# Output rows scattered by POOL in chunks, and up products that read x3T at an address held in a PE register

**Trace summary.** The page is one execution under the profiler, slowest core; times in us unless marked ns, Lnnn a source line. Parts: engine busy times, 40 slices in busy tenths (PEclk is TensorE's granted clock), DMA queues, the critical chain, the costliest instruction groups (busy, mean ns, idle before and its releaser), DMA issues.

```text
span 548.1 us, 12741 instructions
## 1 busy us (share of the span) xinstructions
PE 490.1 (89%) x4267; PEld 394.0 (72%) x4267; DVE 396.3 (72%) x1102; ACT 323.1 (59%) x710; POOL 306.6 (56%) x416
## 2 busy tenths in 40 slices
PE   4899999999999676699999999999999999999992
PEld 3788888888887454476877777777677777777781
DVE  2277587687686776577877977887887887788673
ACT  3664675675662133457667668657757756756553
POOL 6844364264374122066576576676676667567562
PEclk9799999999999788889999999999999999999997
DMA  5610000000000000000000000000000000000001
GB/s 151 145 32 2 22 21 4 21 22 3 3 2 4 0 1 2 0 2 0 2 1 1 20 1 1 21 1 2 19 2 1 21 0 2 20 1 20 1 0 39
DMA packets 15062, 8.37 MB, mean 15 GB/s; under 512 B 1587, under 2 KB 14998, under 8 KB 14998
## 3 DMA queue, kind: packets, MB, share of 16 engines
q1 hardware_dynamic: 14998, 7.56, 5.2%
HBM read 5.46 MB, written 2.10 MB: 14 GB/s over the span
## 4 chain that ended last, share of the span: by engine, by line
PE 48%; DVE 18%; issue 13%; POOL 10%; ACT 9%; POOLq 1%; DVEq 0%; DMA 0%; SPq 0%; ACTq 0%
PE bank L1464 7%; PE bank0to L1537 5%; POOL hid_lo L956 4%; PE bank L1554 4%; PE bank0to L1468 4%; PE bank L1468 4%; PE bank L1579 4%; PE bank0to L1470 4%; PE bank L1470 4%; PE bank L1469 4%; PE bank0to L1469 4%; ACT x L578 3%; POOL rstd L915 3%; ACT hid_hi L681 2%; DVE cell L1265 2%
## 5 line engine op out<-in xcount | busy, mean ns | idle before, releaser
L956 POOL TENSOR_TENSOR hid_lo<-hid,hid_hi 128x512 fp32r<-128x512 f32 (+1 forms) x111 | 143.7, 1295 | 100.7 <-ACT hid_hi L681 97.6
L1387 DVE TENSOR_TENSOR gu<-bank0to,w_bc 128x512 f32<-128x512 f32 x88 | 60.7, 689 | 36.1 <-PE bank0to L1470 34.3
L1468 PE MATMUL bank0to<-x3T_hi,w_hi 128*128 128x512 f32 (+1 forms) x192 | 79.6, 415 | 1.6 <-DVE x3T_lo L1317 1.6
L1470 PE MATMUL bank0to<-x3T_hi,w_lo 128*128 128x512 f32 (+1 forms) x192 | 76.7, 400 | 0.0
L1469 PE MATMUL bank0to<-x3T_lo,w_hi 128*128 128x512 f32 (+1 forms) x192 | 76.7, 399 | 0.0
L681 ACT ACTIVATE hid_hi<-hid 128x512 fp32r<-128x512 f32 (+1 forms) x112 | 69.8, 624 | 5.0 <-DVE hid L1395 4.6
L1054 DVE TENSOR_TENSOR scores<-bank0to,causal_half 128x768 f32<-128x768 f32 x32 | 30.6, 956 | 40.7 <-PE bank0to L1537 40.6
L1391 DVE TENSOR_TENSOR hid<-gu,bank0to 128x512 f32<-128x512 f32 x64 | 44.0, 688 | 19.1 <-ACT bank0to L670 17.4
L670 ACT ACTIVATE bank0to<-bank0to 128x512 f32<-128x512 f32 x64 | 37.6, 588 | 30.6 <-PE bank0to L1470 30.5
L1468 PE MATMUL bank<-hid_hi,w_hi 128*128 128x512 f32 (+1 forms) x112 | 45.2, 404 | 1.7 <-POOL hid_lo L956 1.7
L1469 PE MATMUL bank<-hid_lo,w_hi 128*128 128x512 f32 (+1 forms) x112 | 44.5, 398 | 0.0
(11 more groups left out here) (228 smaller groups left out, 1176.0 us busy)
## 6 DMA issues: line engine op xcount, KB each, us to landing
x_cur<-in_L_attn_x_dram SPq DMA_DIRECT2D x8, 256.0 KB, 2.8
out_dram<-x SPq DMA_DIRECT2D x8, 256.0 KB, 2.3
w_ff<-in_L_ffn_W_dram SPq DMA_DIRECT2D x2, 704.0 KB, 6.0
w_ff<-in_L_ffn_W_dram SPq DMA_DIRECT2D x8, 88.0 KB, 5.7
w_ff<-in_L_ffn_Ws_dram SPq DMA_DIRECT2D x2, 176.0 KB, 6.2
w_nat<-in_L_attn_W_dram SPq DMA_DIRECT2D x1, 256.0 KB, 3.5
w_raw<-in_L_ffn_weight_int_dram SPq DMA_DIRECT2D x1, 128.0 KB, 3.9
w_ff<-in_L_ffn_Ws_dram SPq DMA_DIRECT2D x1, 128.0 KB, 5.5
```

The lines of the kernel that those rows point to most:

```text
L956: nc.gpsimd.tensor_tensor(hid_lo[b][0:m], hid[b][0:m], hid_hi[b][0:m].bitcast(F32), ALU.subtract)\
L1387: nc.vector.tensor_tensor(gu[j % 2][:], ps_u[j % 2][:], w_bc[p][:], ALU.mult)\
L1468: nc.tensor.matmul(o, w1, x_hi, start=first, stop=False)
L1470: return nc.tensor.matmul(o, w0, x_hi, start=False, stop=last)
```

**Timings so far.**

- time, median of 2 runs: 550.75 us (550.53 to 550.98)
- profiled execution: time / span: 550.89 us / 548.1 us
- PE busy: 490.1 us (89%)
- DVE busy: 396.3 us (72%)
- ACT busy: 323.1 us (59%)
- POOL busy: 306.6 us (56%)
- chain that ended last: PE 48%, DVE 18%, issue 13%, POOL 10%, ACT 9%

**Reference program.**

```python
x = _layernorm(x + linear_attention(x, Wq, Wk, Wv, Wo, bo))     # 16 heads, chunks of 128
x = _layernorm(x + int8_ffn(x, weight_int8, weight_scale, bias))
x = _layernorm(x + gated_recurrence(x, W, b, ln_w, ln_b))       # c = f*c + i*z along the batch axis
# mixture of 8 experts (176 hidden units, the top 2 chosen) plus a shared expert (352)
h  = silu(einsum('tc,ech->eth', x, W1)) * einsum('tc,ech->eth', x, W2)
y  = einsum('eth,ehc,te->tc', h, W3, w) + (silu(x @ Ws1) * (x @ Ws2)) @ Ws3
x = _layernorm(x + y)
```

**Modification.** The eight stores of SyncE are gone. POOL writes each tile with four indirect DMAs of 128 rows, whose row numbers lie in an SBUF table made by iota. For tile t-1 they stand in POOL's program in block 12 of tile t, and for the last tile behind everything else. The two buffers of x3T become halves of one tensor; for tiles 2 to 7 PE loads 0 or 1 from SBUF into a register ahead of each block's up products, and their moving operands are addressed by it.

```diff
+        row_of = sb("row_of", [P, NC], I32)
+        side = sb("side", [P, 2], I32)
...
-        x3T_hi = [sb(f"x3T_hi{p}", [P, TILE], F32R) for p in range(2)]
+        x3T_hi_both = sb("x3T_hi", [P, 2 * TILE], F32R)
+        x3T_lo_both = sb("x3T_lo", [P, 2 * TILE], F32R)
+        x3T_hi = [x3T_hi_both[:, TILE * p:TILE * (p + 1)] for p in range(2)]
...
             # SyncE
-            for t in range(0, NT):
-                store(t)
-            sp.wait_ge(s["out_stored"], 16 * NT)
+            sp.wait_ge(s["out_stored"], 16 * NC)
...
             # POOL
+            nc.gpsimd.iota(row_of[:], pattern=[[P, NC]], base=0, channel_multiplier=1).then_inc(s["rows_known"], 1)
+            nc.gpsimd.iota(side[:], pattern=[[1, 2]], base=0, channel_multiplier=0).then_inc(s["rows_known"], 1)
...
+            def store(t):
+                pool.wait_ge(s["x4_ready"], SUB * (t + 1))
+                for n in range(SUB):
+                    nc.gpsimd.indirect_dma_start(out_rows[:, :], bass.IndirectOffsetOnAxis(row_of[:, SUB * t + n:SUB * t + n + 1], 0),
+                                                 x4[:, n, :], None).then_inc(s["out_stored"], 16)
...
+                    if j == 12 and t:
+                        store(t - 1)
...
             norm_std(3, NT - 1, LN_EPS)
+            store(NT - 1)
...
             # PE, in up(t, p, j)
+                if t > 1:
+                    at = pe.value_load(side[0:1, p:p + 1], min_val=0, max_val=1) * TILE
+                else:
+                    at = TILE * p
+                x_hi = x3T_hi_both[:, bass.ds(at, TILE)]
+                x_lo = x3T_lo_both[:, bass.ds(at, TILE)]
...
-                product3(ps_g[j % 3][0:m], *ff(up_cols(j)[0], m), x3T_hi[p][:], x3T_lo[p][:], True, True)\
+                product3(ps_g[j % 3][0:m], *ff(up_cols(j)[0], m), x_hi, x_lo, True, True)\
...
-                product3(ps_u[j % 2][0:m], *ff(up_cols(j)[1], m), x3T_hi[p][:], x3T_lo[p][:], True, True)\
+                product3(ps_u[j % 2][0:m], *ff(up_cols(j)[1], m), x_hi, x_lo, True, True)\
```

More of the change, by code:

```diff
@@ L181, in build_program @@
         x3 = [sb(f"x3_{p}", [P, SUB, E]) for p in range(2)]
-        x3T_hi = [sb(f"x3T_hi{p}", [P, TILE], F32R) for p in range(2)]
-        x3T_lo = [sb(f"x3T_lo{p}", [P, TILE], F32R) for p in range(2)]
+        x3T_hi_both = sb("x3T_hi", [P, 2 * TILE], F32R)
+        x3T_lo_both = sb("x3T_lo", [P, 2 * TILE], F32R)
+        x3T_hi = [x3T_hi_both[:, TILE * p:TILE * (p + 1)] for p in range(2)]
+        x3T_lo = [x3T_lo_both[:, TILE * p:TILE * (p + 1)] for p in range(2)]
         logits = sb("logits", [P, SUB, EXPERTS])
@@ L306, in build_program @@
             "one_set v_ones state_zero ff_pad_zero w_tr w_tr_copied w8_cast w8T_ready rows_bc_ps rows_bc_ready "
-            "gate_bh_ready quad_ready router_hi router_ready ff_hi ff_split quad_zero "
-            "qquad_ready wT_hi_ready wT_split xThi_ready xTlo_ready xT_ps xT_ready q_ps expq_ready expq_min "
+            "gate_bh_ready quad_ready router_hi router_ready ff_hi ff_split rows_known "
+            "wT_hi_ready wT_split xThi_ready xTlo_ready xT_ps xT_ready q_ps expq_ready expq_min "
             "q_ready k_ps expk_ready expk_min k_ready v_ps v_ready ktok_ps ktok_ready kfirst_zero kheads_p "
@@ L688, in finish_norm @@
             def finish_norm(t, half):
-                act.wait_ge(s["out_stored"], 16 * t)
+                act.wait_ge(s["out_stored"], 16 * SUB * t)
                 if norm_at_once(3, t):
@@ L861, in _ @@
             keep_residual(0, 0)
+            nc.gpsimd.iota(row_of[:], pattern=[[P, NC]], base=0, channel_multiplier=1).then_inc(s["rows_known"], 1)
+            pool.wait_ge(s["rows_known"], 1)
+            nc.gpsimd.iota(side[:], pattern=[[1, 2]], base=0, channel_multiplier=0).then_inc(s["rows_known"], 1)
+            pool.wait_ge(s["rows_known"], 2)
             nc.gpsimd.iota(rev_index[:], pattern=[[0, SUB], [-1, EXPERTS]], base=EXPERTS, channel_multiplier=0,
@@ L957, in block_low @@
                   .then_inc(s["lo_ready"], 1)
+            out_rows = out.rearrange("b t e -> (b t) e")
+            def store(t):
[3 more added lines that the diff above has]
+                                                 x4[:, n, :], None).then_inc(s["out_stored"], 16)
             def moe_tile(t, p, last=False):
@@ L1417, in finish_stats @@
                 if norm_at_once(3, t):
-                    dve.wait_ge(s["out_stored"], 16 * t)
+                    dve.wait_ge(s["out_stored"], 16 * SUB * t)
                     norm_var(3, t, LN_EPS)
@@ L1828, in _ @@
             pe.wait_ge(s["ff_split"], 3 * NT)
+            pe.wait_ge(s["rows_known"], 2)
             def begin(j):
```

**Effect.** The edit cost 6.7% of the run time.

The changed kernel takes 587.84 us (587.72 to 587.96) where the kernel before takes 550.75 us: a ratio of 1.0667, with an interval of 1.0635 to 1.0699. Its profiled execution has a span of 586.0 us, against 548.1.

A forecast was written before the change was run, and what follows sets the result against it. PE was taken to set the pace from tile 2 on, so what its sequencer can't hide is paid in full. 550.75 + 42 (loads) + 7 (scatters in tiles) + 4 (tail) gave about 604 us, between 557 and 660.

The forecast's parts named there:

- Slower: Whole kernel: the change makes it slower by over 2%, given a chance of 0.80.
- The loads: PE, ahead of up products from tile 2 on: 84 register loads, each 1.2 us with arithmetic, 0.5 us exposed: 42 us.
- The scatters' own length: POOL, at each tile's store: four scatters take perhaps 1.2 us each, like POOL's other instructions.
- Their cost in the tiles: POOL's scatters within the tiles: its idle time takes most of 4.8 us per tile, leaving 1 us for each of seven.
- The tail: Behind the last norm: four scatters stand in series where one DMA stood, costing about 4 us.
- The rival: Whole kernel: PE's queue hides the loads, POOL's idle time the scatters; only the tail is left, about 555 us; within 2%: 0.18.

**Why the total fell into the range and the sum was wrong.**

The main cause of the measured 37 us is POOL: its four scatters hold it for 5.4 us at a stretch in each tile, PE gets the next `hid_lo` late, and at the end they stand one behind another. With the scatters alone, and no register load, the kernel took 588.45 us; with both, 587.84; with the loads alone, 557.62.

- **"Slower" and the range (557 to 660 us, likeliest 604).** Both held. The sum of 42 us for loads, 7 us for scatters in the tiles and 4 us for the tail came near the time by luck, through terms that were wrong in opposite directions.
- **The loads: the step that failed.** The prediction had 0.5 us of each of 84 loads exposed, since PE's sequencer was thought to reach a load only 0.7 us ahead of the array. The 0.11 us that it took for the sequencer's share of a matmul is a quarter of the 0.44 us that four transposes take in the chain of waits, and prices no sequencer. With the loads alone the kernel lost 5.9 us from the first tile's end to the last's, 0.07 us a load (5.9 / 84). In the last tile, which was the example given for a small lead, they cost nothing at all. They show where PE had stood waiting just before, for a group of four short matmuls: behind one, an up product started 1.03 us after the start of the transposes, instead of 0.42 us. Why only there, no run shows. Together with the scatters the loads add nothing that can be measured. That PE's waits for POOL take them up is the likely reason: three of these waits are 3.23 or 3.24 us with the scatters alone, and 2.27 to 2.35 us with the loads too.
- **The scatters' own length: nearly right.** Taken as 1.2 us each, they measured 0.96 us and a gap of 0.30 us. The Trainium skill ("DMA: Bandwidth & Descriptors", section "Latency and other measured facts") gives about 1 us for the first byte of a DMA issued from GpSimd, and puts it down to the time that GpSimd's cores need to emit it. POOL's 0.96 us for each scatter is of that size, though the trace shows POOL's time and not the first byte.
- **Their cost in the tiles: mis-sized.** The prediction allowed 1 us for each of seven tiles, because POOL idles for about 9 of 30 us. They cost 30.7 us alone. POOL's idle time is spread in pieces of mostly under 2 us between blocks, and in the kernel before `hid_lo` was ready only 1.5 to 2.2 us ahead of the product that reads it; idle time that comes later can't feed PE now. Four plain subtractions in the same place, which move nothing outside SBUF, show it: they cost 14.7 us in the tiles when they held POOL for 4.0 us, and 28.6 us at 5.1 us, with single waits of PE of 1.77 and 2.9 us, which is the hold less 2.2 us. So POOL's time makes nearly all of the loss: about 2 us (30.7 - 28.6) are left for the scatter as a DMA, its own hold is 0.3 us longer, and the runs with the 5.1 us hold lie 3.8 us apart. With the scatters spread over four blocks, POOL was about as busy as with the four together (340.7 us against 338.4), PE's wait for `hid_lo` fell to 4.9 us, and the tiles still lost 15.0 us. There PE waited 8.1 us (1.3 before) for a result of the recurrence, and the DVE product ahead of that result took 2.0 to 3.6 us instead of 0.69, beside runs of `hid_lo` on POOL. So breaking up the hold takes away half of the loss; the other half stays, in part by another way.
- **What multiplies it.** The wait for `hid_lo` grew from 1.7 us before to 20.6 us with the scatters alone. The rest comes behind it. A DVE add of 0.69 us took up to 4.18 us while POOL worked off its backlog, and PE, having idled 2.60 us, ran soon after it resumed at half of its clock: matmuls 0.43 us apart instead of 0.23, for some 3 us. The loss by the clock wasn't isolated. By its rows the mean granted clock of four stretches of 30 us was 0.94, 0.94, 0.94 and 0.90, together 0.28 short of the full clock, which is some 17 us at half clock (twice 0.28 x 30); at half clock half of the time is lost where PE sets the pace, so as an estimate at most about 8 us in these stretches.
- **The tail: 4 us predicted, 6 us measured.** From the end of the last tile's down products to the end of the program it took 14.8 us, against 8.8. Of the difference, 5.1 us lie behind the start of the first store (7.8 us against 2.7): four scatters one after another, then 2.2 us of landing. The tail's store wasn't changed by itself in any run.
- **The rival (555 us: loads vanish, idle time takes the scatters, only the tail is left).** It was right about the loads and the tail, and wrong about the idle time.

**What to carry to other kernels.**

Here a helper engine that was 56% busy had no room for a run of instructions longer than its lead of 2.2 us over the engine that it feeds: compare the unbroken length of what you add with that lead, not the sum with the idle share, and look at what else the delayed instructions will then run beside. DMAs issued from an engine on the feeding chain cost it their issue time one by one (0.96 us and a gap of 0.30 us each), so a store that a spare queue issues in 0.37 us is better left there. The register loads were nearly free where PE ran without a wait, and showed where it had just waited.

**What the runs showed of the hardware.**

- A DVE add of two SBUF operands waited for POOL until POOL paused, not for one instruction. With POOL held for 5.1 us by four subtractions in each tile, and the output stored by SyncE, the timelines of DVE and then of POOL in the same stretch:

```profile
370.89 2.91 DVE L1260 TENSOR_TENSOR y_ffn<-y_ffn,x_b 128x512 f32<-128x512 f32 x1 [2.05 <-POOL x_b L888]
```

```profile
369.50 1.28 POOL L888 TENSOR_TENSOR x_b<-x_all,rows_bc 128x512 f32<-128x512 f32 x1
370.74 2.50 POOL L968 TENSOR_TENSOR hid_lo<-hid,hid_hi 96x512 fp32r<-96x512 f32 x2
```

  The add ends at 373.80, 0.56 us behind POOL's second instruction (373.24), and takes 0.69 us when POOL is still. DVE's products with one operand in PSUM took 0.69 us throughout. The Trainium skill ("SBUF — State Buffer", section "Who interferes with whom") says that a DVE instruction with two SBUF inputs contends with a GpSimd instruction that reads SBUF, and calls the port pair that they share an exclusive lock. The trace agrees (2.91 against 0.69 us), and here the block lasted through two POOL instructions in a row, in the kernel after through three (4.18 us).
- PE's single wait in a tile was the length of POOL's hold less its lead: 1.77 us at 4.0 us of hold and 2.9 us at 5.1 us, where `hid_lo` had been 2.2 us early. The longer hold, 6.6 us more over the six tiles that it can delay, cost 9.5 us more by the medians (578.85 - 569.33), and 13.9 us more in the tiles of the profiled executions (28.6 - 14.7), which are runs of 565.75 and 581.04 us. That it costs more than its own length isn't clear of the spread of the runs. In these two executions PE's clock differs too: of the eight stretches of 30 us from 300 to 540 us, one had a mean granted clock below 1.00 with the shorter hold (0.94), and five with the longer (four of 0.94, one of 0.89).
